# Graph attention over 8192 nodes: another start and end of the program, and the low parts of the first pair moved to GpSimd

**Profile.** The page is one execution under the profiler, slowest core; times in us unless marked ns, Lnnn a source line. Parts: engine busy times, 40 slices in busy tenths (PEclk is TensorE's granted clock), DMA queues, the critical chain, the costliest instruction groups (busy, mean ns, idle before and its releaser), DMA issues.

```text
span 981.0 us, 24297 instructions
## 1 busy us (share of the span) xinstructions
PE 948.7 (97%) x8473; PEld 832.5 (85%) x8597; DVE 870.5 (89%) x1184; ACT 640.3 (65%) x813; POOL 718.9 (73%) x1042
## 2 busy tenths in 40 slices
PE   4889899999999999999999999999999999999997
PEld 3467788888888888888888888888888888888886
DVE  7899988988998898889889988898899888988893
ACT  5987666776666667766666677666666766666670
POOL 5395888768777986877789768777886877778800
PEclk9999999999999999999999999999999999999999
DMA  7445998879888987988898879888977988898820
GB/s 255 181 185 216 353 346 301 292 270 350 296 303 304 341 296 287 332 305 290 309 344 297 294 252 365 300 297 315 342 291 279 317 326 290 298 335 309 303 94 16
DMA packets 92606, 281.44 MB, mean 287 GB/s; under 512 B 48432, under 2 KB 56752, under 8 KB 60848
## 3 DMA queue, kind: packets, MB, share of 16 engines
q0 software_dynamic: 76800, 251.84, 70.4%
q1 hardware_dynamic: 15792, 29.44, 8.2%
HBM read 276.89 MB, written 4.19 MB: 287 GB/s over the span
## 4 chain that ended last, share of the span: by engine, by line
PE 89%; DVE 3%; ACT 3%; POOL 2%; issue 1%; DMA 1%; SPq 0%; DVEq 0%; ACTq 0%
PE acc_plus L1074 45%; PE acc_minus L1075 45%; POOL uv L337 2%; ACT hn L473 1%; DMA uv<-in_x_dram 1%; DVE hn L895 0%; ACT uv L558 0%; DVE edge L772 0%; ACT code L429 0%; ACT uv L480 0%; DVE plus L792 0%; DVE uv L663 0%; SPq L279 0%; DVE code L782 0%; DVE uv L337 0%
## 5 line engine op out<-in xcount | busy, mean ns | idle before, releaser
L1074 PE MATMUL acc_plus<-uv,plus 128*128 128x258 f16 x4096 | 903.5, 273 | 9.6 <-POOL uv L337 6.2
L1075 PE MATMUL acc_minus<-uv,minus 128*128 128x258 f16 x4096 | 903.6, 273 | 0.0
L273 POOL DMA_DIRECT2D raw<-in_adj_dram x960 | 662.3, 710 | 178.7 <-DVE edge L772 134.4
L429 ACT ACTIVATE code<-s2row,s_now 128x1024 int8<-128x1024 f32 x480 | 508.6, 1137 | 63.9 <-DVE plus L792 62.9
L1074 PEld LDWEIGHTS acc_plus<-uv,plus 128*128 128x128 fp8e4 x4096 | 400.9, 98 | 58.2 <-POOL uv L337 8.7
L1075 PEld LDWEIGHTS acc_minus<-uv,minus 128*128 128x128 fp8e4 x4096 | 401.2, 98 | 48.4
L772 DVE TENSOR_SCALAR edge<-raw 128x4096 uint8<-128x4096 int32 x124 | 278.6, 2288 | 9.3 <-issue 9.2
L792 DVE STREAM_TRANSPOSE plus<-code 128x1024 uint32<-128x1024 uint32 x128 | 159.4, 1245 | 56.9 <-PE acc_minus L1075 52.0
L782 DVE SCALAR_TENSOR_TENSOR code<-code,edge 128x1024 uint32<-128x1024 uint32 x128 | 157.2, 1228 | 8.0
L459 ACT ACTIVATE hn<-hn 128x256 f32<-128x256 f32 x32 | 13.4, 417 | 206.9 <-DVE hn L836 206.9
L797 DVE TENSOR_SCALAR minus<-plus 128x1024 uint32<-128x1024 uint32 x128 | 90.4, 706 | 4.4
(11 more groups left out here) (117 smaller groups left out, 286.6 us busy)
## 6 DMA issues: line engine op xcount, KB each, us to landing
raw<-in_adj_dram POOLq DMA_DIRECT2D x960, 256.0 KB, 4.6
raw<-in_adj_dram SPq DMA_DIRECT2D x64, 128.0 KB
raw<-in_adj_dram SPq DMA_DIRECT2D x32, 256.0 KB
uv<-in_x_dram SPq DMA_DIRECT2D x16, 256.0 KB, 5.1
hn<-in_x_dram SPq DMA_DIRECT2D x32, 128.0 KB, 4.0
out_dram<-hn SPq DMA_DIRECT2D x32, 128.0 KB, 4.5
w_sb<-in_L_gnn_W_dram SPq DMA_DIRECT2D x1, 64.0 KB, 3.5
a_sb<-in_L_gnn_a_dram SPq DMA_DIRECT2D x2, 0.5 KB, 3.3
```

The costliest lines, as they stand in the source:

```text
L273: eng.dma_start(raw_rows[q][32 * g:32 * g + 32, s, :], adj_view[g, q // 2, 2 * (q % 2) + s, n, :, :, :]).then_inc(landed, 16)
L429: act.activation(code[:, slot, s * CC:(s + 1) * CC], s2row[:, h * CC:(h + 1) * CC], ACT.Sign, bias=bias).then_inc(signs_ready, 1)
L1074: pe.matmul(acc_plus[par][:, 0:2 * R], plus8[slot][:, gr % NT, k, :], uv[:, j, 0:2 * R], **ends)
L1075: ins = pe.matmul(acc_minus[par][:, 0:2 * R], minus8[slot][:, gr % NT, k, :], uv[:, j, UW:UW + 2 * R], **ends)
```

**Old kernel.**

| | before |
|---|---|
| time, median of 3 runs | 983.16 us (982.96 to 984.97) |
| profiled execution | 982.67 us, its span 981.0 us |
| TensorE matmul busy | 948.7 us (97%) |
| VectorE busy | 870.5 us (89%) |
| GpSimd busy | 718.9 us (73%) |
| ScalarE busy | 640.3 us (65%) |
| mean granted TensorE clock | 0.996 |

**Computes.**

```python
h0 = jnp.maximum(_layernorm(x, axis=-1), 0.0)        # x: 8192 x 128
h = h0 @ W                                           # W: 128 x 128
s1, s2 = h @ a[:128, 0], h @ a[128:, 0]
e = jax.nn.leaky_relu(s1[:, None] + s2[None, :], negative_slope=0.2)
scores = jnp.where(adj > 0, e, -9e15)
x = x + jax.nn.elu(jax.nn.softmax(scores, axis=1) @ h)
```

**Patch.**

- `LOW_DVE` goes from six groups to group 0 alone: GpSimd makes 31 of the 32 low parts, VectorE one.
- VectorE evacuates nine of the 16 transposed groups instead of five; the groups that GpSimd normalises are the odd ones.
- s1 and s2 come from one product (`s_along`, 16 columns each of `wa_rep`) and one transpose (`s_turn`); a second product (`s2row_along`) gives the row s2. Before, s1 had a product of its own (`s1_along`) and four small transposes. The order of the rows of a block changes with it (`x_tiles`, `out_tiles`, `adj_view`).
- The statistics of the next part of x are taken between the dependent steps of the present one, and part 1 of x has a semaphore for each quarter.
- The comparison of the first chunk's `adj` is cut in two, and the order of VectorE's, ScalarE's and TensorE's work in the first pair changes.
- A block pair's loads of x and its stores go out as four transfers instead of one.
- The last pair is finished by blocks (`finish_last`), and its store goes out by blocks, that of the second block on two queues.

```diff
--- before.py
+++ after.py
...
-    x_tiles = x.rearrange("(n l m r) f -> n m l r f", l=4, m=32, r=2)
+    x_tiles = x.rearrange("(n h l e o r) f -> n h o e l r f", h=2, l=4, e=8, o=2, r=2)
     x_quarters = x.rearrange("(g i p m) f -> g p i m f", g=NQ, p=P, m=GP)
-    out_tiles = out.rearrange("(n l m r) f -> n m l r f", l=4, m=32, r=2)
-    adj_view = adj.rearrange("(n l s e r) (g c) -> g r s n e l c", l=4, s=NS, e=8, r=2, g=NQ)
+    out_tiles = out.rearrange("(n h l e o r) f -> n h o e l r f", h=2, l=4, e=8, o=2, r=2)
+    adj_view = adj.rearrange("(n h l e o r) (g c) -> g r h o n e l c", h=2, l=4, e=8, o=2, r=2, g=NQ)
...
-        FINISH_STEPS = 9
-        POOL_GROUPS = (2, 3, 6, 7, 10, 11, 14, 15)
-        DVE_EVACS = (9, 10, 11, 13, 15)
-        LOW_DVE = (0, 9, 11, 13, 14, 15)
+        FINISH_STEPS, HALF_STEPS = 9, 8
+        POOL_GROUPS = (1, 3, 5, 7, 9, 11, 13, 15)
+        DVE_EVACS = (4, 8, 9, 10, 11, 12, 13, 14, 15)
+        LOW_DVE = (0,)
...
+        def load_xres(eng, n):
+
+            for s in range(NS):
+                eng.dma_start(xres[32 * s:32 * s + 32, :, :], x_tiles[n, s // 2, s % 2, :, :, :, :])\
+                    .then_inc(xres_landed, 16)
+
+        def store_result(eng, n):
+
+            for s in range(NS):
+                eng.dma_start(out_tiles[n, s // 2, s % 2, :, :, :, :], result[32 * s:32 * s + 32, :, :])\
+                    .then_inc(result_stored, 16)
+
+        def store_half(eng, par, parts):
+
+            for s in parts:
+                eng.dma_start(out_tiles[NI - 1, s // 2, s % 2, :, :, par, :], result[32 * s:32 * s + 32, par, :])\
+                    .then_inc(result_stored, 16)
...
-            for i in range(1, XP):
+            for g in range(NQ):
+                load_x(sp, 1, (g,), x_followed[g])
...
-            sp.dma_start(out_tiles[NI - 1, :, :, :, :], result[:, :, :]).then_inc(result_stored, 16)
-            sp.wait_ge(result_stored, 16 * NI)
+            store_half(sp, 0, range(NS))
+            sp.wait_ge(result_ready, NI + 1)
+            store_half(sp, 1, (0, 1))
+            sp.wait_ge(result_stored, 16 * NS * (NI + 1))
...
-            normalise(1)
+            normalise(2)
             spread_wa()
-            root(1)
             evacuate(0)
             evacuate(1)
+            root(1)
+            evacuate(2)
+            evacuate(3)
             normalise(4)
-            evacuate(2)
-            normalise(5)
-            evacuate(3)
+            normalise(6)
             root(2)
-            evacuate(4)
+            evacuate(5)
+            s2_rows(0)
+            evacuate(6)
             normalise(8)
-            evacuate(5)
-            evacuate(6)
-            normalise(9)
+            evacuate(7)
             root(3)
-            evacuate(7)
-            evacuate(8)
-            normalise(12)
-            normalise(13)
-            s2_rows(0)
-            evacuate(12)
             act.wait_ge(weights_step, 3)
             act.activation(small[:, 3:4], small[:, 2:3], ACT.Sqrt, scale=float(F)).then_inc(bound_root, 1)
+            normalise(10)
+            normalise(12)
+            normalise(14)
             act.wait_ge(minus_one, 1)
             act.activation(small[:, 11:12], small[:, 7:8], ACT.Exp)
-            evacuate(14)
             s2_rows(1)
...
-            s2_rows(2)
             act.wait_ge(bscaled_ready, 1)
             act.activation(bexp[:, :, :], bexp[:, :, :], ACT.Copy, scale=FP16_TOP).then_inc(bexp_ready, 1)
-
-            s2_rows(3)
+            den_highs(0)
             high_parts(0)
-            den_highs(0)
+            s2_rows(2)
             signs(0, 1, (0,))
             high_parts(1)
             signs(0, 1, (1,))
             high_parts(2)
+            s2_rows(3)
             signs(0, 1, (2, 3))
...
             scale_plus(NI - 1, 0)
+            last_exponential(0)
             scale_plus(NI - 1, 1)
-            elu_exponential(NI - 1)
+            last_exponential(1)
+            act.wait_ge(result_ready, NI + 1)
+            store_half(act, 1, (2, 3))
...
+            def statistics(i, count):
+
+                for k in range(taken[i], min(taken[i] + count, NQ * GP) if i < XP else 0):
+                    g, m = k // GP, k % GP
+                    if i < 2 and m == 0:
+                        dve.wait_ge((x_started, x_followed)[i][g], 16)
+                    elif i >= 2 and k == 0:
+                        dve.wait_ge(x_landed[i], 16 * NQ)
+                    dve.bn_stats(stats[:, NQ * (GP * i + m) + g, :], x_sb[:, i, g, m, :]).then_inc(stats_taken, 1)
+                    taken[i] = k + 1
...
+            def s_turn(i):
+
+                dve.wait_ge(s_mm, i + 1)
+                dve.transpose(s_turned[:, 16 * i:16 * (i + 1), :],
+                              s_ps[i % 2][:, :].rearrange("p (j b) -> p j b", b=32))\
+                    .then_inc(s_turned_parts, 1)
...
+            def finish_last(par):
+
+                base = FINISH_STEPS * (NI - 1) + HALF_STEPS * par
+                half = slice(par, par + 1)
+                if par == 0:
+                    dve.wait_ge(result_ready, NI - 1)
+                dve.wait_ge(sums_ready, NB - 1 + par)
+                dve.scalar_tensor_tensor(den[:, half], sums[:, half, F], 0.0, sums[:, half, F],
+                                         ALU.is_equal, ALU.add).then_inc(finish_step, 1)
+                dve.tensor_scalar(empty[:, half], sums[:, half, F], 0.0, None, ALU.is_equal).then_inc(finish_step, 1)
+                dve.wait_ge(finish_step, base + 1)
+                dve.reciprocal(rden[:, half], den[:, half]).then_inc(finish_step, 1)
+                dve.wait_ge(finish_step, base + 2)
+                dve.tensor_scalar(fallback[:, par, :], mean_h[:, :], empty[:, half], None,
+                                  ALU.mult).then_inc(finish_step, 1)
+                dve.wait_ge(finish_step, base + 3)
+                dve.tensor_scalar(rscale[:, half], rden[:, half], h_bound[:, :], None, ALU.mult).then_inc(finish_step, 1)
+                dve.wait_ge(finish_step, base + 5)
+                dve.scalar_tensor_tensor(y[:, par, :], sums[:, par, 0:F], rscale[:, half], fallback[:, par, :],
+                                         ALU.mult, ALU.add).then_inc(finish_step, 1)
+                dve.wait_ge(finish_step, base + 6)
+                dve.tensor_scalar(ymin[:, par, :], y[:, par, :], 0.0, None, ALU.min).then_inc(finish_step, 1)
+                if par == 0:
+                    dve.wait_ge(xres_landed, 16 * NS * NI)
+                    dve.wait_ge(result_stored, 16 * NS * (NI - 1))
+                dve.scalar_tensor_tensor(positive[:, par, :], y[:, par, :], 0.0, xres[:, par, :],
+                                         ALU.max, ALU.add).then_inc(finish_step, 1)
+                dve.wait_ge(finish_step, base + 8)
+                dve.wait_ge(elu_exp, NI + par)
+                dve.scalar_tensor_tensor(result[:, par, :], yexp[:, par, :], -1.0, positive[:, par, :],
+                                         ALU.add, ALU.add).then_inc(result_ready, 1)
...
-                variances(i)
-                inverse_roots(i)
+            variances(1)
+            inverse_roots(1)
+            weights_largest()
+            variances(2)
+            evacuate((4,))
+            inverse_roots(2)
+            variances(3)
+            evacuate((8,))
+            inverse_roots(3)
+            s_turn(0)
             evacuate((9,))
+            first_edges(0, 2, 0)
             evacuate((10,))
-            s2_turn(0)
             evacuate((11,))
-            s1_turn(0)
-            weights_largest()
+            s_turn(1)
+            evacuate((12,))
             evacuate((13,))
-            s2_turn(1)
+            bound()
+            s1_copy((0,))
+            evacuate((14,))
             evacuate((15,))
-            s1_copy((0,))
-            bound()
-            s2_turn(2)
+            first_edges(0, 2, 1)
+            s_turn(2)
+            s_turn(3)
+            s2_largest()
             column_means()
-            s2_turn(3)
-            s2_largest()
-            first_edges(0)
             s2_shifts()
...
-            codes(0, 0)
             dve.wait_ge(bscaled_ready, 1)
             scaled_factors(0)
+            codes(0, 0)
             masks(0, 0, first=True)
-            s1_turn(1)
+            s1_copy((1, 2, 3))
             low(0)
             scaled_factors(1)
-            s1_turn(2)
             scaled_factors(2)
             first_edges(1)
-            s1_turn(3)
             scaled_factors(3)
-            codes(0, 1)
-            s1_copy((1, 2, 3))
-            scaled_factors(4)
-            scaled_factors(5)
             dve.wait_ge(mean_mm, 1)
             dve.tensor_copy(mean_h[:, :], mean_ps).then_inc(mean_step, 1)
+            codes(0, 1)
+            scaled_factors(4)
             masks(0, 1, first=True)
+            scaled_factors(5)
             scaled_factors(6)
             first_edges(2)
             scaled_factors(7)
@@ -927,19 +996,15 @@
```

(222 more changed lines are left out.)

25 lines of the change are left out of this document (12 added, 13 removed).

**Forecast.** VectorE was taken as the busiest engine of the first pair, with GpSimd becoming its limit after the change. Start 3.5, first pair 3 and end 1 sum to 7.5 us off 983.2: 975.5 us, range 971 to 981.

**Outcome.** The kernel needs nearly the same time, 0.33% more.

The changed kernel takes 986.19 us (985.17 to 987.88, 13 runs) against 982.79 us for the kernel before in the same session, a ratio of 1.0033 with a 95% interval of 1.0026 to 1.0041. It is slower by 3.4 us.

What follows compares the result with a forecast made beforehand.

Steps and rivals of the forecast that it cites:

- the 46 us for GpSimd's low parts: First pair: GpSimd makes all 31 low parts at 1.49 us each, 46 us, and becomes the limit.
- the terms at both ends: First pair: low parts begin some 6 us behind the first factors; masks, transpose and shift after them take some 3.5 us.
- The price of a low part: First pair: one low part on GpSimd costs 38.74/26 = 1.49 us.
- VectorE's relief of five low parts: First pair: VectorE loses five low parts of about 0.96 us each, some 5 us; the pair gains only about 3 us.
- The start: Before the first scaled factors: fewer ScalarE evacuations, no small s1 transposes, half a comparison moved ahead; 3.5 us off.
- The end: Last accumulator's scaling to the store's issue, 4.35 us: one block finished ahead, the other on half the elements; 1 us off.
- The loop: Behind about 101 us: TensorE runs without gaps, only transfers get smaller; no change expected.
- The other side that was named: First pair: GpSimd low parts slowed to about 1.9 us take 59 us, second pair 9 us later, about 985 us; slower 0.07.

**Why the prediction was wrong.**

**The main cause of the slower time is a ring of waits in the first pair.** The change issues the fourth of the TensorE products that make the row s2 behind the products of group 1, and these wait for GpSimd's low parts (the remainders that the rounding to fp16 leaves). ScalarE's signs and then its high parts of group 3 wait for that product, and GpSimd waits for those high parts: 4.69 us idle on GpSimd, and 6.04 us on VectorE, which waits for the signs. With this one product ahead of the products of group 0, and nothing else altered, the kernel took 981.32 us instead of 986.19, 4.9 us less and level with the kernel before (ratio 0.999, 0.998 to 1.0).

**The step that failed is the 46 us for GpSimd's low parts.** The prediction let them begin some 6 us behind the first scaled factors, gave all 31 together 46 us without a gap, and added 3.5 us to the second pair: about 56 us where 59.3 stood. In the changed kernel the first low part came 1.44 us behind the first factors, but GpSimd then waited 3.19 us for the next high part, so that the other 30 began at 6.65 us; these took 54.59 us (48.93 busy, 4.69 idle in the ring), and 3.76 us followed: 65.00 us. With the fourth product ahead it was 6.64, 49.91 and 3.76 us, 60.31 together. So the terms at both ends nearly held, and GpSimd did become the limit; the 46 us did not hold. Of the 8.6 us above them 4.69 are idle time in the ring, for which the prediction had no term: it summed busy times and left out the order in which the engines' lists wait on each other. Another 2.9 us are the busy time of the low parts, and the rest is shorter waits and work between them.

**The price of a low part was mis-sized as well.** 1.49 us was the mean of 26 of them; 31 of them took 50.96 us, 1.64 us each, 5.0 us more than the 46 of the sum. (The first of them, 2.02 us, was done ahead of the other 30, so 2.9 us of it show above.)

**The price depends on what VectorE does at that moment.** Beside VectorE's comparisons a low part took 3.2 us; with the comparisons held back until all low parts were made, it took 1.16 us, and the two comparisons 4.49 us instead of 6.25. The Trainium skill, "SBUF — State Buffer", section "Who interferes with whom", says that GpSimd's port pair is the second one of VectorE, and that when a VectorE instruction uses this pair too, whichever was issued first keeps it to its end while the other waits; the trace agrees in the times, since 3.2 us is about a low part of 1.16 us and a comparison of 2.25 us together. That run still took 986.08 us: the comparisons had to be made afterwards.

**So moving low parts from VectorE to GpSimd bought nothing.** VectorE's relief of five low parts was to shorten the first pair. In all three orders of the program in which it was tried, the first pair was longer with them on GpSimd: by 2.74 us in the kernel before (985.56 us, 2.8 us slower, with this move alone), by 1.37 us in the changed kernel (986.19 us, against 984.87 with them back on VectorE), and by 1.14 us with the fourth product ahead (981.32 against 980.98 us, times that the runs do not tell apart). With them on VectorE it is the full engine, 56.05 of 59.17 us; with them on GpSimd TensorE's last products of the first pair wait for GpSimd's last ones, which meet VectorE's comparisons for the second.

**The start was right in size.** 3.5 us were expected off the time to the first scaled factors; they came 2.98 us sooner (41.66 to 38.68 us), and in the four other profiles with this start at 39.05 to 39.70 us. Which of its edits gave this was not tried.

**The end: 1 us expected, 0.27 us lost.** The path from the last scaling to the store's issue did become shorter by 0.91 us (4.35 to 3.44), as expected. But the last store, now cut into pieces on two queues, took 3.71 us from its issue to the end of the span, where the one transfer took 2.53. The prediction had no term for the store. The trace puts this on the issues: the two on ScalarE's queue took 2.21 us where one on SyncE's took 0.58, and behind them it was 1.50 us to the end where it was 1.95. No run with another store was made.

**The loop was right:** 872.86 us from the second pair to the last matmul in both kernels, with four transfers in place of one for x and the result.

**The other side that was named** (low parts at 1.9 us each, 985 us) came out near the time, but by luck: they took 1.64 us each, and the rest was GpSimd's idle time. Its own sum was off too: 31 low parts at 1.9 us are 59 us in place of 46, so 13 us later and not 9, which would have been about 988 us.

Sum: 2.98 us gained at the start, 5.71 us lost in the first pair and 0.27 at the end, 3.0 us slower by the profile and 3.4 us by the medians.

**What to carry to other kernels.**

When engines work through their lists in order, follow each new position of an instruction through the lists of all engines that wait for it: what feeds an engine's next work should not stand behind a wait on that engine's present work. Price an instruction on GpSimd by what VectorE does beside it, not by its mean, and do not count work that is moved between the two as gained before a run shows it. Price a finish to the landing of its last store, not to the store's issue.

**What the runs showed of the hardware that was not expected.**

The window view of the changed kernel around the ring (PE, PEld, DVE, ACT, POOL, then clock):

```profile
46.00:50.00 4.00, 0.69 (x7) 0.48 (x6) 4.00 (x5) 1.93 (x3) 4.00 (x3) 1.00 0.51 184
50.00:54.00 4.00, 4.00 (x21) 1.68 (x20) 0.03 (x1) 0.69 (x2) 1.89 (x2) 0.57 0.46 154
```

After 4 us in which TensorE worked 0.69 us, its granted clock fell to a mean of 0.57, most of that stretch at the 1.2 GHz level. The fourth product fell into it and took 1.93 us for its eight matmuls, so the ring was 0.9 us longer than it would have been at 2.4 GHz. In the run with this product ahead of group 0, it was made 9.5 us sooner and took 1.06 us; the clock fell there too, after 4 us in which TensorE worked 0.76 us, but other products met it. The same view of that run, at the fourth product and where the clock was low:

```profile
41.84:42.90 1.06, 1.06 (x10) 0.22 (x9) 1.03 (x2) 0.69 (x1) 0.67 (x1) 1.00 0.51 186
46.00:50.00 4.00, 0.76 (x7) 0.57 (x6) 4.00 (x5) 4.00 (x7) 4.00 (x3) 1.00 0.50 192
50.26:53.68 3.42, 3.42 (x18) 2.95 (x17) 2.86 (x5) 2.46 (x5) 3.42 (x3) 0.50 0.47 167
```
